# Layer norm of the next chunk of x in stage one: the last step on GpSimd in place of VectorE

### Which function is being tuned?

```python
def _layernorm(x, axis=-1, eps=1e-05):
    m = jnp.mean(x, axis=axis, keepdims=True)
    v = jnp.var(x, axis=axis, keepdims=True)
    return (x - m) / jnp.sqrt(v + eps)
...
xn = _layernorm(x, axis=-1)
x = x + attention(xn) + feed_forward(xn)
```

### What does the change do?

The four `tensor_scalar` operations that write `xn` (subtract the mean, multiply by the inverse deviation) leave VectorE's stream and go to GpSimd's. VectorE keeps the reciprocal, at the same place between the halves of v. In GpSimd's stream the four operations for chunk k + 1 stand behind the last part of the keys of chunk k. VectorE's writing of the next mean and variance now waits for GpSimd to be through with them.

```diff
@@ gpsimd
+            def normalise(k, u):
+
+                pool.wait_ge(x_loaded[u], 16 * (k // 2 + 1))
+                pool.wait_ge(norm_step, 4 * k + 4)
+                for t in range(TILES):
+                    s = nc.gpsimd.tensor_scalar(xn[:, t], x_in[:, u, t], mean_var[:, t, 0:1], rstd[:, t:t + 1],
+                                                ALU.subtract, ALU.mult)
+                s.then_inc(xn_ready, 1)
+
             pool.wait_ge(setup_dve, 2)
+            normalise(0, 0)
...
                         nc.gpsimd.tensor_tensor(parts[:, i, c, 2], rest[:, i, c], parts[:, i, c, 1],
                                                 ALU.subtract).then_inc(third_part, 1)
+                normalise(k + 1, 1 - u)
@@ vector, take_moments
                 dve.wait_ge(norm_step, 4 * k + 1)
+                if k > 0:
+                    dve.wait_ge(xn_ready, k)
                 for t in range(TILES):
                     s = nc.vector.bn_aggr(mean_var[:, t], stats[:, t])
...
-            def normalise(k, u):
+            def invert_std(k):
 
                 dve.wait_ge(std_ready, k + 1)
                 nc.vector.reciprocal(rstd[:, :], std[:, :]).then_inc(norm_step, 1)
-                dve.wait_ge(norm_step, 4 * k + 4)
-                for t in range(TILES):
-                    s = nc.vector.tensor_scalar(xn[:, t], x_in[:, u, t], mean_var[:, t, 0:1], rstd[:, t:t + 1],
-                                                ALU.subtract, ALU.mult)
-                s.then_inc(xn_ready, 1)
 
             take_moments(0, 0, 1)
-            normalise(0, 0)
+            invert_std(0)
...
                     if c == 0:
-                        normalise(k + 1, 1 - u)
+                        invert_std(k + 1)
```

### What does the profiler show before the change?

The page is one execution under the profiler, slowest core; times in us unless marked ns, Lnnn a source line. Parts: engine busy times, 40 slices in busy tenths (PEclk is TensorE's granted clock), DMA queues, the critical chain, the costliest instruction groups (busy, mean ns, idle before and its releaser), DMA issues.

```text
span 3330.0 us, 74008 instructions
## 1 busy us (share of the span) xinstructions
PE 3146.4 (94%) x32826; PEld 1030.5 (31%) x32826; DVE 2701.1 (81%) x2541; ACT 2451.8 (74%) x2735; POOL 343.2 (10%) x491
## 2 busy tenths in 40 slices
PE   6788876999999999999999999999999999999998
PEld 3344431232322323232323232323232232323222
DVE  3399875989898988989898989898989898998400
ACT  4455535878778787878787878787877878787876
POOL 2333343000000220000001210000002200000000
PEclk9899987999999999999999999999999999999999
DMA  4544457020202450201104430202024502020000
GB/s 119 134 126 126 125 128 96 3 35 3 28 21 28 61 74 15 29 9 19 25 14 55 61 54 7 32 3 35 14 28 61 80 9 29 9 28 9 9 14 8
DMA packets 158244, 147.10 MB, mean 44 GB/s; under 512 B 53331, under 2 KB 147542, under 8 KB 157910
## 3 DMA queue, kind: packets, MB, share of 16 engines
q1 hardware_dynamic: 139766, 104.24, 15.0%
q0 software_dynamic: 16256, 37.64, 8.3%
q10 hardware_dynamic: 1888, 0.28, 0.1%
HBM read 86.26 MB, written 55.05 MB: 42 GB/s over the span
## 4 chain that ended last, share of the span: by engine, by line
PE 65%; ACT 10%; DVE 7%; issue 3%; DMA 0%; SPq 0%; DVEq 0%
PE outs L1185 23%; PE scores L1243 23%; PE scores L1146 9%; ACT probs L990 7%; PE scores L1135 4%; ACT masks L247 2%; PE misc L1117 2%; PE misc L1174 2%; DVE index_scores L260 2%; DVE top L258 2%; DVE maxima L1008 2%; DVE left_out L264 1%; PE misc L1160 1%; PE misc L1166 1%; PE misc L231 1%
## 5 line engine op out<-in xcount | busy, mean ns | idle before, releaser
L990 ACT ACTIVATE probs<-scores 128x1024 f32<-128x1024 f32 x2048 | 1981.7, 1022 | 597.0 <-PE scores L1146 568.7
L258 DVE MAX8 top<-index_scores 128x8 f32<-128x1920 f32 x512 | 1104.1, 2156 | 10.1 <-issue 0.9
L1185 PE MATMUL outs<-probs,v_sb 128*17 128x512 f32 x8192 | 1081.3, 599 | 20.7 <-ACT probs L990 12.5
L260 DVE MATCH_REPLACE8 index_scores<-top,index_scores 128x1920 f32<-128x1920 f32 x512 | 1097.0, 2143 | 0.0
L1243 PE MATMUL scores<-queries,keys 99*128 99x512 bf16 x3840 | 1002.6, 383 | 25.8 <-DMA queries<-shift_parts 21.3
L1243 PEld LDWEIGHTS scores<-queries,keys 99*128 99x128 bf16 x3840 | 297.3, 98 | 1065.1 <-ACT probs L990 449.8
L1146 PE MATMUL scores<-masks,exclude_diag 32*32 32x512 bf16 x15360 | 419.9, 385 | 6.5 <-issue 6.5
L1146 PEld LDWEIGHTS scores<-masks,exclude_diag 32*32 32x32 bf16 x15360 | 132.4, 87 | 416.8 <-issue 416.7
L1008 DVE TENSOR_REDUCE maxima<-misc 128x4 f32<-128x512 f32 x256 | 174.5, 682 | 71.9 <-PE misc L1117 71.9
L1185 PEld LDWEIGHTS outs<-probs,v_sb 128*17 128x17 f32 x8192 | 136.7, 95 | 283.6 <-issue 150.9
L1027 DVE RECIPROCAL inverse<-misc 128x16 f32<-128x16 f32 x64 | 15.9, 248 | 214.2 <-PE misc L1160 214.2
(11 more groups left out here) (109 smaller groups left out, 1701.3 us busy)
## 6 DMA issues: line engine op xcount, KB each, us to landing
queries<-q_parts SPq DMA_DIRECT2D x96, 256.0 KB, 9.6
keys<-k_parts POOLq DMA_DIRECT2D x96, 256.0 KB, 11.3
q_parts<-parts SPq DMA_DIRECT2D x32, 384.0 KB, 2.7
k_parts<-parts SPq DMA_DIRECT2D x32, 384.0 KB, 2.7
x_in<-in_L_attn_x_dram SPq DMA_DIRECT2D x18, 512.0 KB, 3.8
values<-v_out SPq DMA_DIRECT2D x16, 544.0 KB, 5.8
residual<-res SPq DMA_DIRECT2D x16, 512.0 KB, 3.0
y<-residual SPq DMA_DIRECT2D x16, 512.0 KB, 3.9
```

The costliest lines, as they stand in the source:

```text
L258: self.nc.vector.max(self.top8[:, :], self.index_scores[p][:, :]).then_inc(self.topk_step, 1)
L260: self.nc.vector.match_replace(self.index_scores[p][:, :], self.top8[:, :], self.index_scores[p][:, :], -1.0)\
L990: nc.scalar.activation(probs[s % 2][:, 2 * h:2 * h + 2], scores[:, buf * 2 * CHUNK:(buf + 1) * 2 * CHUNK] .rearrange("p (a s) -> p a s", a ...
L1185: mm = nc.tensor.matmul(outs[32 * j:32 * j + V_COLS, :], v_sb[:, q, j, kt * V_COLS:(kt + 1) * V_COLS], probs[s % 2][:, j], start=kt == 0, ...
```

### How fast was the old version?

| what | value |
|---|---|
| time, median of three | 3337.27 us (3335.37 to 3337.88) |
| profiled execution, its time / its span | 3332.28 us / 3330.0 us |
| PE busy, whole span | 3146.4 us (94%) |
| VectorE (DVE) busy, whole span | 2701.1 us (81%) |
| ScalarE (ACT) busy, whole span | 2451.8 us (74%) |
| GpSimd (POOL) busy, whole span | 343.2 us (10%) |
| 220 to 320 us (in stage one): PE / DVE / ACT / POOL busy | 86.08 / 93.41 / 54.92 / 32.80 us of 100 |

### What happened to the run time?

Change in run time: +0.65%.

The change made the kernel slower. Six runs gave a median of 3359.12 us (3350.79 to 3362.33) against 3336.32 us for the kernel before (six runs); the ratio is 1.0065, with a 95% interval of 1.0049 to 1.0081. Four more runs of the same kernel, on another occasion, gave 3357.5 us and 1.0061 (1.0046 to 1.0077). The profiled execution took 3362.33 us, with a span of 3360.4 us. It is the slowest of the six: the two profiled executions lie 30.1 us apart (3362.33 and 3332.28 us), the medians 22.8 us.

A forecast was written before the change was run, and what follows sets the result against it. TensorE and VectorE were taken to bound stage one in turns. About 1 us gained at each of six chunk ends, 6 us, and nothing in stage two: 3337.3 - 6 = 3331 us, range 3324 to 3339 us.

The forecast's parts named there:

- GpSimd's time: Stage one, normalising x: four 128x256 tiles estimated at 1.3 to 2.4 us on GpSimd, so the transposes mostly start in time.
- The rival: Six chunk ends: GpSimd takes 4.6 us in all, transposes start 1.2 us later, about 7 us, 3344 us; slower 0.09.
- The gain that was forecast: Six later chunk ends where TensorE waits for VectorE: at most 1.38 us each, together no more than 8.7 us.
- The early chunks: First four chunks, TensorE bounds: work taken off VectorE is off the path, GpSimd has over 3 us to spare.

### Why was the prediction wrong?

The prediction was 3331 us with a range of 3324 to 3339 us; the kernel took 3359.12 us, 0.65% more than before (interval 0.49% to 0.81%).

**The main cause.** GpSimd takes 4.83 us to normalise the four tiles of a chunk, VectorE took 1.38 us. From the fifth chunk on that makes x late at six chunk ends, and TensorE waits 19.4 us in all where it had waited 8.7 us for VectorE; and behind each of these waits TensorE runs at half clock for some microseconds, which costs 16.3 us in all where it was 5.0 us. The first chunk starts 3.5 us later besides. With GpSimd's share cut from four tiles to one from the second chunk on (three tiles left out), and every handover kept, the kernel took 3328.5 us; with two tiles on each engine it took 3334.57 us beside 3332.87 us for the kernel before.

**The step that failed: GpSimd's time.** The prediction put the four operations at 1.3 to 2.4 us, by scaling a one-input cast (0.63 us for 128x512) and a two-input operation (1.16 us) with the number of elements. Measured: 4.83 us for the four, 1.21 us for a 128x256. By the cast's time for an element it would have been 0.3 us; the operation with two steps and two per-partition scalars is four times that. The rows that it drew on had no `tensor_scalar` on GpSimd, and a range from other operations was taken for a bound. The Trainium skill, page "GPSIMD Engine Reference", section "4.1 Engine selection", advises VectorE for elementwise work, calling GpSimd about half as fast with two inputs and roughly at line rate with one. The traces agree on the advice, but not on the second figure for this operation: it has one tensor input and took 3.5 times VectorE's time; the measurement decides.

**The rival was right in its cause and too small in its size.** The prediction named a way to the other side. It said that each 128x256 could take as long as a two-input 128x512, 1.16 us, and priced this at 7 us. The duration was that (1.21 us); the loss was 23 us. It expected each of six waits to grow by about 1.2 us, and at four of them they did (1.3 to 1.4 us); at the other two they grew by 3.1 and 2.35 us, 10.7 us in all. Those two are the ends at which GpSimd took 5.57 and 5.88 us in place of 4.83; that covers the 1.05 us beyond 1.3 at one of them and 0.74 of the 1.8 us at the other. And it left out two things. The first chunk, counted among the four where the work was off the path, starts 3.5 us later, because TensorE has nothing to do ahead of it. And the clock: with 2 to 4 extra matmuls filled into the six late waits, and GpSimd as slow as before, the kernel took 3336.78 us, while with the same number of extra matmuls at the start, where they fill no late wait, it took 3353.68 us. The prediction's sums had no term for TensorE's clock, though in the trace of before the granted clock was 0.89 in the stretches from 334 and from 393 us, behind waits of 1.84 and 1.73 us, and 1.00 behind one of 0.78 us. The Trainium skill, page "TensorE: Matmul & The Clock Gate", section "HAM oscillation — how this bites in real kernels", describes a loop in which the wait of every tile puts TensorE back to half rate; the trace agrees for the six waits for GpSimd, with 3.54 to 3.78 us for four matmuls that take 1.98 us elsewhere.

**The gain that was forecast exists.** The prediction said that taking 1.38 us off VectorE gains at chunk ends where VectorE is late, up to 8.7 us in all. With one tile in place of four on GpSimd (three left out) the kernel was 4.4 us faster than before (0.9982, interval 0.9970 to 0.9993). In its trace stage two began 6.7 us earlier than before although the first chunk started 4.5 us later, so some 11 us came from the later chunks: 2.5 us of waiting ahead of the transposes in place of 8.7, and none of the 5.0 us of half clock. In the kernel as changed none of it arrives: VectorE's waits for TensorE's feed-forward bank grow from 15.6 to 28.9 us.

**The early chunks.** That the second to fourth chunk would not notice was right, but closely: x is ready 0.5 us ahead of its transposes, where the prediction saw GpSimd over 3 us to spare. Of the 4.2 us between x and the transposes before the change, the longer operations took 2.8 us (4.84 in place of 2.07), and 0.9 us went because GpSimd was still at its last part of the keys when the reciprocal came.

**What was not the cause.** The place behind the keys: at five of the six late ends GpSimd was through with them some 1 us before VectorE's reciprocal came, at the sixth the keys held it up for 1.0 us; and the order is the same in the fast version with one tile. The new wait ahead of the mean and variance: it is in that fast version as well. VectorE's other operations: they take what they took before (2150 and 2142 ns for the two passes of the top 64).

**What stays open.** Stage two may be shorter with extra matmuls in TensorE's stream, wherever they stand: it took 2839.3 to 2847.6 us of the span in the three kernels that had them and 2848.3 to 2855.3 us in the five profiles without. With the extra matmuls at the start the kernel took 3353.68 us, without them 3357.5 and 3359.12 us; the ratios' intervals overlap, and no run here tells whether that is real. Open is also why the wait for the first index queries was 2.65 us longer after the change (22.32 and 19.67 us).

### What carries over to other kernels?

Before work moves to an engine that looks idle, time that very operation there, with its kinds of operands and its shape: another operation's time for an element is no bound. Then ask what the handed-over result releases: here it is the first matmul of the next chunk, so each microsecond of GpSimd's beyond the slack was paid by TensorE, and by its clock again. When a wait of TensorE grows, look at how long the matmuls behind it take; a split by tiles (here two and two) can keep the wait where it was.

### What did the runs show of the hardware?

- GpSimd's `tensor_scalar` (subtract, multiply, two per-partition scalars, f32) takes 1.21 us for 128x256, while its `tensor_tensor` takes 1.16 us and its cast 0.63 us for 128x512 in the same trace.
- Matmuls that compute nothing useful made the changed kernel faster (3336.78 us; 3353.68 us with as many of them at the start): filled into waits of 2 to 4 us they let the four matmuls behind take 1.98 us at all six ends, with a granted clock of 1.00 in four of five such stretches and 0.94 in one, and ended stage one 14.1 us earlier.
- The length of a wait alone didn't say whether the clock fell. Behind a wait of 1.66 us before the change the matmuls ran at full clock, behind one of 1.73 us at half; behind the same wait of 2.12 us at half in one execution and at full clock in another.
- GpSimd's four operations were longer in two chunks, and in both they overlap in time with VectorE's one `tensor_scalar` from SBUF to SBUF that is left. Timeline of POOL, then of DVE, kernel after:

```profile
286.29 5.57 POOL L481 TENSOR_SCALAR xn<-x_in,mean_var,rstd 128x256 f32<-128x256 f32 x4 [1.07 <-DVE rstd L647]
...
315.61 4.83 POOL L481 TENSOR_SCALAR xn<-x_in,mean_var,rstd 128x256 f32<-128x256 f32 x4 [1.01 <-DVE rstd L647]
```

```profile
286.02 1.13 DVE L264 TENSOR_SCALAR left_out<-index_scores 128x1920 bf16<-128x1920 f32 x1
```

The Trainium skill, page "SBUF — State Buffer", section "Who interferes with whom", names `tensor_scalar` among VectorE's operations that can lock a port pair against GpSimd. The traces agree: 0.74 us more here and 1.05 us more in the other (5.88 us from 347.00 us), and before the change VectorE's four took 2.07 us in the early chunks, beside GpSimd's parts of the keys, and 1.38 us alone.
